# Warming products, bias products and ScalarE's constants at the start of an audio tower kernel

## What was changed

Nine warming products are run in place of six. The bias products of tiles 1 and 2 stay ahead of the turns of tile 0, that of tile 3 moves between chunks 1 and 2 of tile 0's embedding, and that of tile 0 stays behind the turns. VectorE clears the twelve columns of `eps_4`, which ScalarE's square roots read as bias, ahead of `ffn_b_raw` and `ones_r`.

```diff
-WARM_START, WARM_STATS, WARM_RSTD, WARM_SCALE = 6, 2, 3, 3
+WARM_START, WARM_STATS, WARM_RSTD, WARM_SCALE = 9, 2, 3, 3
...
             keep_warm(WARM_START, acc[TILES - 1])
             pe.wait_ge(bias_ones_ok, 1)
             pe.wait_ge(tok_b_landed, 16)
-            for t in range(1, TILES):
-                begin_with_bias(t)
+            begin_with_bias(1)
+            begin_with_bias(2)
             patch_transposes(0)
             begin_with_bias(0)
-            embed(0, {KIN - 2: lambda: patch_transposes(1)})
+            embed(0, {2: lambda: begin_with_bias(TILES - 1), KIN - 2: lambda: patch_transposes(1)})
...
             nc.vector.memset(first_ones[0:1, :], 1.0).then_inc(bias_ones_ok, 1)
+            for i, eps in enumerate(ROOTS.values()):
+                nc.vector.memset(eps_4[:, i:i + 1], 4.0 * eps).then_inc(eps_ok, 1)
             nc.vector.memset(ffn_b_raw[:], 0.0).then_inc(ffn_b_cleared, 1)
             nc.vector.memset(ones_r[:].bitcast(F32), 1.0).then_inc(ones_ok, 1)
-            for i, eps in enumerate(ROOTS.values()):
-                nc.vector.memset(eps_4[:, i:i + 1], 4.0 * eps).then_inc(eps_ok, 1)
```

## The computation

```python
def tok(x, W, b, g1, b1, g2, b2):          # x (64, 125, 64)
    x = x[:, :112, :].reshape(64, 7, 1024)  # 448 rows of patches
    x = layer_norm(x, g1, b1, 1e-6)
    x = jnp.einsum('bpd,dh->bph', x, W) + b # 1024 -> 512
    return layer_norm(x, g2, b2, 1e-6)
h = tok(...)
h = h + attention(layernorm(h))             # 16 heads of 128, causal
h = h + ffn(layernorm(h))                   # 512 -> 512, input rounded to fp8
```

## The kernel as it stood

| what | value |
|---|---|
| time, median of 3 runs | 266.09 us (265.77 to 267.23) |
| profiled execution | 266.61 us, span 264.8 us |
| TensorE busy | 256.3 us, 97% of the span |
| VectorE, ScalarE busy | 157.7 us (60%), 124.8 us (47%) |
| granted TensorE clock, 0 to 48 us | 1.00 in every stretch of 4 us |
| share of the 16 DMA engines, 0 to 4, 4 to 8, 8 to 12 us | 0.42, 0.85, 1.01 |
| pieces of the embedding weights, issue to landing | 4.2 us the fastest, 7.0 median, 8.6 the slowest |

### Profiler output for the unedited kernel

The page is one execution under the profiler, slowest core; times in us unless marked ns, Lnnn a source line. Parts: engine busy times, 40 slices in busy tenths (PEclk is TensorE's granted clock), DMA queues, the critical chain, the costliest instruction groups (busy, mean ns, idle before and its releaser), DMA issues.

```text
span 264.8 us, 3840 instructions
## 1 busy us (share of the span) xinstructions
PE 256.3 (97%) x1422; PEld 218.0 (82%) x1422; DVE 157.7 (60%) x321; ACT 124.8 (47%) x216; POOL 0.2 (0%) x4
## 2 busy tenths in 40 slices
PE   7999999999899999999999999999999999999984
PEld 5444447898799999999999999999999999998662
DVE  6257977825828913962493269038723968934884
ACT  2567864444714543533361445425343642536680
POOL 0000000000000000000000000000000000000000
PEclk9999999999999999999999999999999999999999
DMA  5999030141080053032306210630230020000004
GB/s 163 346 272 398 6 119 0 26 155 59 9 308 2 15 186 119 1 110 88 119 0 198 76 43 0 198 119 0 62 136 0 2 79 0 2 0 0 0 4 139
DMA packets 7585, 23.57 MB, mean 89 GB/s; under 512 B 1251, under 2 KB 1715, under 8 KB 7446
## 3 DMA queue, kind: packets, MB, share of 16 engines
q1 hardware_dynamic: 7574, 23.42, 27.2%
HBM read 22.50 MB, written 0.92 MB: 88 GB/s over the span
## 4 chain that ended last, share of the span: by engine, by line
PE 91%; DVE 5%; DMA 1%; issue 1%; ACT 1%; DVEq 0%; ACTq 0%
PE bank L312 14%; PE bank L314 14%; PE bank L313 14%; PE acc L353 10%; PE acc L454 9%; PE bank L429 5%; PE bank L438 5%; PE acc L458 4%; PE acc L648 3%; PE bank L444 3%; PE acc L342 2%; PE bank L421 2%; PE bank L518 2%; PE bank L336 1%; DMA tok_b_rows<-tok_b 1%
## 5 line engine op out<-in xcount | busy, mean ns | idle before, releaser
L312 PE MATMUL bank<-ht_hi,qkvw_hi 128*128 128x448 f32 (+1 forms) x192 | 69.5, 362 | 0.9 <-issue 0.9
L314 PE MATMUL bank<-ht_hi,qkvw_lo 128*128 128x448 f32 (+1 forms) x192 | 69.1, 360 | 0.0
L313 PE MATMUL bank<-ht_lo,qkvw_hi 128*128 128x448 f32 (+1 forms) x192 | 69.1, 360 | 0.0
L942 DVE TENSOR_TENSOR qkvw_lo<-raw_qkv,qkvw_hi 128x1536 fp32r<-128x1536 f32 x16 | 28.1, 1754 | 35.6 <-ACT qkvw_hi L680 35.6
L312 PEld LDWEIGHTS bank<-ht_hi,qkvw_hi 128*128 128x128 f32 x192 | 36.1, 188 | 3.9 <-issue 1.2
L314 PEld LDWEIGHTS bank<-ht_hi,qkvw_lo 128*128 128x128 f32 x192 | 36.1, 188 | 2.8
L313 PEld LDWEIGHTS bank<-ht_lo,qkvw_hi 128*128 128x128 f32 x192 | 36.1, 188 | 2.7
L353 PE MATMUL acc<-tokw_raw,xt 128*112 128x512 f32 x64 | 28.5, 592 | 0.0
L680 ACT CAST qkvw_hi<-raw_qkv 128x1536 fp32r<-128x1536 f32 x16 | 23.5, 1470 | 0.0
L1112 DVE COPY prob_t<-bank 112x448 f32<-112x448 f32 x8 | 5.0, 625 | 29.1 <-PE bank L421 29.1
L353 PEld LDWEIGHTS acc<-tokw_raw,xt 128*112 128x112 f32 x64 | 10.9, 177 | 13.6 <-issue 10.9
(11 more groups left out here) (145 smaller groups left out, 392.8 us busy)
## 6 DMA issues: line engine op xcount, KB each, us to landing
raw_qkv<-heads_w SPq DMA_DIRECT2D x16, 768.0 KB, 4.3
raw_out<-heads_w SPq DMA_DIRECT2D x16, 256.0 KB, 4.6
tokw_raw<-tok_w SPq DMA_DIRECT2D x4, 512.0 KB, 7.0
x_in<-patches SPq DMA_DIRECT2D x3, 448.0 KB, 10.0
ffnw_raw<-ffn_w SPq DMA_DIRECT2D x1, 1024.0 KB, 16.0
out<-h_sb SPq DMA_DIRECT2D x3, 224.0 KB, 2.6
x_in<-patches SPq DMA_DIRECT2D x2, 224.0 KB, 2.8
g_row<-tok_g SPq DMA_DIRECT2D x1, 224.0 KB, 11.1
```

Of the source, the lines that this page charges most:

```text
L312: nc.tensor.matmul(ps, hi, whi, start=first, stop=False, skip_group_check=True)
L313: nc.tensor.matmul(ps, hi, wlo, start=False, stop=False, skip_group_check=True)
L314: return nc.tensor.matmul(ps, lo, whi, start=False, stop=last, skip_group_check=True)
L942: return nc.vector.tensor_tensor(dst, src, hi.bitcast(F32), ALU.subtract)
```

## Expected

TensorE was taken to set the pace in the first 11 us: turns 2.1 us earlier, less 0.86 us for the moved bias product, net 1.3 us saved, constants 0. Forecast 265.0 us, range 264.2 to 266.2 us.

## Timing with the edit

The edit saved 0.59% of the run time.

| what | before | changed |
|---|---|---|
| median of 6 runs | 266.53 us (265.77 to 267.35) | 265.04 us (264.47 to 265.40) |
| ratio, 95% interval | | 0.9941 (0.9916 to 0.9966) |
| profiled execution, span | 266.61 us, 264.8 us | 264.47 us, 262.7 us |
| TensorE busy | 256.3 us | 255.0 us |
| a later set of runs, beside each other | 266.19 us, 29 runs | 265.19 us, 12 runs: 0.9958 (0.9940 to 0.9977) |

The kernel is faster, by 1.5 us in the first set of runs and by 1.0 us in the later one.

A forecast was written before the change was run, and what follows sets the result against it.

The forecast's parts named there:

- The early products run at half speed until about 9.5 us: TensorE's start: bias records of 0.90 us ahead of the turns, 0.43 us behind, so 1.2 GHz up to about 9.5 us.
- Nine warming products end at 4.9 us and close the rest: TensorE's start: nine products last 3.9 us, ending past the bias row's landing, so the rest from 3.62 to 4.23 us goes.
- Full speed then comes near 6.2 us: TensorE: full speed, some 5.2 us behind the rest before, was estimated to come as long behind the first warming product.
- The two bias products end near 7.3 us; net 1.3 us saved: Ahead of tile 0's turns: bias products from 4.9 us; turns start 2.1 us earlier, less 0.86 us for the moved product.
- Moving the bias product itself: Tile 0's embedding: the bias product moved between chunks 1 and 2 costs 0.86 us there.
- Clearing the constants first is worth 0: ScalarE's start: the table load comes forward, but the first root waited for the moments, so 0 gained.
- Waits may take back tenths: Embedding: waits for weight pieces may take back some tenths; the third patch tile's chain has just enough room.
- Most of it reaches the end: After the embedding: later work follows TensorE's ends, so most of the 1.3 us should reach the end.
- The way to a slower kernel, that the rise does not move: TensorE's start: bias products start 0.7 us later at half speed, worth 0.34 us: 266.4 us; slower by over 0.5% had 0.04.

## Looking back

### Why the prediction was right, and what it missed

The forecast was 265.0 us (264.2 to 266.2); the kernel went from 266.53 to 265.04 us. The main cause: three more warming products close a rest of 0.6 us that TensorE had between its warming and its first bias product, and with that it rises from half to full speed sooner, so that the products in between cost 0.43 us a record instead of 0.85. All four profiles of kernels with a rest there rose at 8.7 us or later, all five without one at 7.5 us or earlier. Each microsecond of earlier rise gives half a microsecond. In the two first profiles the rise came at 5.8 instead of 9.6 us: 3.8/2 = 1.9 us, less about 0.2 us because the bias products start 0.5 us later, is the 1.7 us by which the embedding ended earlier (40.16 against 41.84 us). That pair flatters the change. Over all profiles the rise came at 6.3 us on average with nine products and no rest and at 9.1 us with six and the rest: 2.8/2 = 1.4 us, less 0.2, is 1.2 us, between the 1.5 and 1.0 us of the two sets of runs. What shows it in the times: the three kernels with the closed rest that were timed together, whole or with one of the other two parts left out, took 265.19 to 265.43 us beside 266.19 us for the kernel before; either of the other parts alone took 266.22 and 266.46 us beside 266.14.

The forecast time was close, but the larger chance (0.53) was given to a change within 0.5%, and 0.43 to faster by more. The first set of runs came out 0.59% faster and the later one 0.42%, so which of the two it is lies within the noise.

Step by step:

- *The early products run at half speed until about 9.5 us.* Right, read from record durations alone (0.90 against 0.43 us). The profile prints a granted clock of 1.00 there, but only because the trace's rows on the clock begin later: at 9.43 us in the kernel before and at 5.62 us in the changed one, with the full level. The Trainium skill, "TensorE: Matmul & The Clock Gate", Part 1, has the engine start at 1.2 GHz and rise to 2.4 GHz under sustained work; these record durations and clock rows agree.
- *Nine warming products end at 4.9 us and close the rest.* Right: they end at 4.74 us, and the bias products follow without a gap.
- *Full speed then comes near 6.2 us, as long behind the first product as it came behind the rest.* The size holds as a middle, not as a rule. With the rest closed, five profiles rose at 4.9, 5.8, 6.3, 7.0 and 7.5 us, two of these (5.8 and 7.0) being of one and the same kernel. With six products and the rest, three rose at 8.7, 9.0 and 9.6 us. The prediction had one number where there is a spread from execution to execution. The same page and part of the Trainium skill says that this point shifts from run to run, by 0.5 us either way, because the chip's watch over activity doesn't start with the kernel. The shift is seen here, but it is larger: 1.2 us between two executions of one kernel and 2.6 us over the five profiles.
- *The two bias products end near 7.3 us; net 1.3 us saved.* They ended at 6.96 us in the first profile and 7.60 us in the second, and 1.7 and 1.15 us were saved at the turns of tile 1 (14.72 and 15.24 against 16.39 us). The saving was too small for the one and too large for the other, because the rise was placed between the two. A slip stands in the sum besides: from 9.62 to 7.3 us the turns start 2.3 us earlier and not 2.1, which makes 1.5 us net and not 1.3.
- *Moving the bias product itself.* The prediction counted it as nothing gained but 0.86 us paid later, which is right: moved alone, the turns of tile 0 took its place at half speed (1.21 in place of 0.77 us) and the time stayed (266.22 us).
- *Clearing the constants first is worth 0.* Right: the table load started 0.66 us earlier and the first root still waited for its moments; done alone it took 266.46 beside 266.14 us, a ratio of 1.0006 (0.9975 to 1.0037).
- *Waits may take back tenths.* Small: the turns of tile 0 took 0.88 instead of 0.77 us, and chunk 2 of the weights can hold TensorE until near 11.1 us. That second wait was seen in one execution, with nine warming products alone: full speed at 4.9 us, and 0.36 us of standing still for the weights, so that the extra 0.9 us of early rise brought nothing over the changed kernel.
- *Most of it reaches the end.* Right. In the second profile of the changed kernel 1.15 us were saved at the turns of tile 1, and the span was as much shorter (263.7 against 264.8 us). In the first pair of profiles the span was even 2.1 us shorter. Of the 0.4 us over the 1.7 us, 0.13 us is an idle gap of TensorE near 70 us, which was 0.77 us in one execution of the changed kernel and 0.90 us in the other; where the rest comes from stays open.
- *The way to a slower kernel, that the rise does not move,* did not come. Its premise is partly true, though. With nine warming products and then 0.94 us of rest, four of ten executions took 267.5 to 268.0 us, one profiled with full speed at 10.8 us, and six took 265.4 to 266.0 us. A rest seems to make the late rise possible, not certain.

Left open: nine warming products alone came out at 0.9984 (0.9967 to 1.0002), the whole change beside another set of runs of the kernel before at 0.9958 (0.9940 to 0.9977). The intervals overlap, and each of the other parts was worth nothing alone and at most 0.24 us beside the nine; whether 0.1 to 0.4 us belong to them together was not settled.

Open too is how much is the closed rest and how much the longer warming. No kernel closed the rest with six products. Nine products and a rest gave a late rise in the one profile, so more warming is not enough for an early rise every time; but six of its ten executions took 265.4 to 266.0 us, which leaves it a part.

A third point bears on the slowest executions of the kernel before. Among 60 of them, 12 show a mean granted clock of 0.994 over the execution, the others 0.999 or 1.000, and these 12 took 266.88 to 267.95 us. None of them was profiled. By an estimate from that mean, 0.006 x 265.5 = 1.6 us of clock is missing in them, which if it falls among the products would by itself make them that much longer. Without the 12, the kernel before had medians of 266.03 and 265.98 us, still 0.5 to 0.8 us above the kernels with nine products and no rest that were timed beside it. So most of the gain does not hang on them, but whether they are slow by a late rise or by a clock that fell again was not shown.

### What to carry to other kernels

Read TensorE's speed from how long equal records take, early and late, and not from the granted clock that a profile prints for the start: here it printed 1.00 up to the rise. Where warming products end before the first real product can start, add enough to reach it: three more here cost 1.1 us of otherwise idle or half-speed time and gave 1.0 to 1.5 us. Moving work out of the half-speed phase only put other work into it here: the turns took 1.21 us in place of 0.77, and the time stayed.

### What the runs showed of the hardware that was not expected

- The point of full speed differs between executions of one kernel by over a microsecond (5.8 and 7.0 us; the trace's clock rows begin at 5.62 and 6.87 us).
- Closing the rest took away the longest executions above all: the kernel before took 265.17 to 267.77 us over 29 runs, the changed kernel 264.75 to 265.89 us over 12. The fastest fell by 0.4 us, the slowest by 1.9 us. That a late rise made the longest ones is not shown, as no execution of the kernel before over 266.61 us was profiled.
- A mean granted clock of 0.994 went with 266.88 us or more in all 12 such executions of the kernel before, and with 264.98 to 265.92 us in the 9 such executions of the four kernels with nine products and no rest, timed beside it. In the first profile of the changed kernel (mean 0.998) the clock falls at 261.62 us, behind the last product, which ends at 258.93 us: a fall there costs nothing.
- A rest of 0.94 us behind nine warming products split the executions into two groups, 265.4 to 266.0 and 267.5 to 268.0 us, with nothing in between. The one profiled, of the upper group, rose at 10.8 us.
